# State-space stage: the feed-forward's up product read by ScalarE and multiplied on GpSimd for four of six blocks

## What was changed

For the first four blocks of the feed-forward, in the seven chunks whose back runs beside scans, ScalarE copies the up product from its bank into a new SBUF buffer (one unit or two after the product), and GpSimd multiplies it into ff, one unit later than VectorE did. The bank is free once it is copied. Blocks five and six, and the whole back of the last chunk, stay with VectorE. The semaphore that counted the products is split in two, one for each engine.

```diff
+BY_POOL = 4
-    "ffn_product": (30, 34, 40, 45, 49, 53), ...
+    "ffn_up": (29, 33, 39, 44), "ffn_product": (31, 35, 41, 46, 49, 53), ...
+        up = sb("up", [P, CH])
...
-            def back(u, c, q):
+            def back(u, c, q, alone=False):
+                for b in range(BY_POOL):
+                    if not alone and u == AT["ffn_product"][b]:
+
+                        pool.wait_ge(s_gu, c * FB + b + 1)
+                        pool.wait_ge(s_up, c * BY_POOL + b + 1)
+                        g.tensor_tensor(ff[:, b, :], ff[:, b, :], up[:, :], ALU.mult).then_inc(s_ff, 1)
...
+                    if not alone and b < BY_POOL and u == AT["ffn_up"][b]:
+                        act.wait_ge(s_fullK[1], c * K_USES + 3 + b)
+                        wait(act, s_ff, c * BY_POOL + b)
+                        a.activation(up[:, :], pK[1][:, :], ACT.Copy).then_inc(s_up, 1)
...
-                            used = c * FB + b - (1 if alone and b else 0)
-                            wait(pe, (s_gu, s_ff)[bank], used)
+                            if bank == 0:
+                                wait(pe, s_gu, c * FB + b - (1 if alone and b else 0))
+                            elif alone:
+                                wait(pe, s_ffd, c * (FB - BY_POOL) + b - (1 if b else 0))
+                            elif 0 < b <= BY_POOL:
+                                pe.wait_ge(s_up, c * BY_POOL + b)
+                            else:
+                                wait(pe, s_ffd, c * (FB - BY_POOL) + max(b - BY_POOL, 0))
...
-                            pe.wait_ge(s_ff, FB * (c + 1))
+                            if alone:
+                                pe.wait_ge(s_ffd, c * (FB - BY_POOL) + FB)
+                            else:
+                                pe.wait_ge(s_ff, BY_POOL * (c + 1))
+                                pe.wait_ge(s_ffd, (FB - BY_POOL) * (c + 1))
...
-                    if u == AT["ffn_product"][b]:
+                    if (alone or b >= BY_POOL) and u == AT["ffn_product"][b]:
                         dve.wait_ge(s_gu, n)
                         dve.wait_ge(s_fullK[1], c * K_USES + 3 + b)
-                        v_.tensor_tensor(ff[0:m, b, :], ff[0:m, b, :], back_bank(1, b, alone)[0:m, :], ALU.mult).then_inc(s_ff, 1)
+                        v_.tensor_tensor(ff[0:m, b, :], ff[0:m, b, :], back_bank(1, b, alone)[0:m, :], ALU.mult).then_inc(s_ffd, 1)
```

More of the change, by code:

```diff
@@ L775 @@
     "ffn_sigmoid": (28, 32, 38, 43, 47, 51), "ffn_gate": (29, 33, 39, 44, 48, 52),
-    "ffn_product": (30, 34, 40, 45, 49, 53), "down": (54, 55, 56, 57, 58, 59, 60, 61), "x2": (60, 63),
+    "ffn_up": (29, 33, 39, 44), "ffn_product": (31, 35, 41, 46, 49, 53), "down": (54, 55, 56, 57, 58, 59, 60, 61), "x2": (60, 63),
 }
@@ L949, in mamba @@
         s_gu = sem("gu")
+        s_up = sem("up")
+        s_ffd = sem("ffd")
         s_ff = sem("ff")
@@ L1151, in _ @@
             for u in range(UNITS):
-                back(u, CHUNKS - 1, 1)
+                back(u, CHUNKS - 1, 1, alone=True)
                 early(u)
```

## What the kernel has to compute

```python
y = jnp.einsum('bldn,bln->bld', h, Cm) + z * Dp          # h: the scan over time, 16 states x 512 channels
x = residual + jnp.einsum('ble,de->bld', ssm_out, out_proj_w)
hn = rmsnorm(x, ffn_norm_w)
ff = jnp.einsum('blh,dh->bld',
       jax.nn.silu(jnp.einsum('bld,hd->blh', hn, ffn_gate_w)) * jnp.einsum('bld,hd->blh', hn, ffn_up_w),
       ffn_down_w)                                        # hidden width 704: five blocks of 128 and one of 64
return x + ff
```

## The kernel as it stood

| what | value |
|---|---|
| median of 3 runs | 2454.95 us (2452.48 to 2456.09) |
| profiled execution | 2453.05 us, span 2451.0 us |
| VectorE (DVE) busy | 1398.9 us, 57% |
| GpSimd (POOL) busy | 1333.3 us, 54% |
| ScalarE (ACT) busy | 967.7 us, 39% |
| TensorE (PE) busy | 2206.2 us, 90% |
| scans on DVE, 512 of them | 650.6 us, 1275 ns each |
| weighted sums on DVE, 480 of them | 351.6 us, 733 ns each |
| scan inputs on POOL, 512 of them | 649.0 us, 1274 ns each |

### Its profile

The page is one execution under the profiler, slowest core; times in us unless marked ns, Lnnn a source line. Parts: engine busy times, 40 slices in busy tenths (PEclk is TensorE's granted clock), DMA queues, the critical chain, the costliest instruction groups (busy, mean ns, idle before and its releaser), DMA issues. The chain is left out here.

```text
span 2451.0 us, 31930 instructions
## 1 busy us (share of the span) xinstructions
PE 2206.2 (90%) x8668; PEld 1337.5 (55%) x8669; DVE 1398.9 (57%) x2059; ACT 967.7 (39%) x1779; POOL 1333.3 (54%) x1122
## 2 busy tenths in 40 slices
PE   6999999999657698888989898987799999999998
PEld 3555666666324455555555646464545556666664
DVE  5212222222169999999999999999734112222222
ACT  3111122221255576767667676755342112212211
POOL 1631444444246969697978878786301713444443
PEclk9999999999879799999999999998999999999999
DMA  5233222222201111111111111121312322222222
GB/s 201 93 106 117 45 45 44 46 43 45 70 27 44 44 40 48 44 48 44 32 62 30 62 31 52 31 78 31 103 43 95 118 85 43 43 45 45 43 45 34
DMA packets 93289, 143.75 MB, mean 59 GB/s; under 512 B 13776, under 2 KB 68752, under 8 KB 90736
## 3 DMA queue, kind: packets, MB, share of 16 engines
q1 hardware_dynamic: 61744, 104.82, 13.0%
q0 software_dynamic: 31424, 37.53, 9.4%
HBM read 102.18 MB, written 40.12 MB: 58 GB/s over the span
## 5 line engine op out<-in xcount | busy, mean ns | idle before, releaser
L1127 POOL TENSOR_TENSOR W<-W,b_Bn 128x512 f32<-128x512 f32 x512 | 649.0, 1274 | 258.6 <-DVE x_all L1568 210.4
L1568 DVE TENSOR_TENSOR_SCAN x_all<-b_dA,b_state,W 128x512 f32<-128x512 f32 x512 | 650.6, 1275 | 16.8 <-ACT b_dA L1280 10.4
L1335 PE MATMUL b_pH<-const,x_all 128*128 128x128 f32 x2048 | 332.0, 289 | 169.3 <-DVE W L1578 135.8
L1280 ACT ACTIVATE b_dA<-W,b_negA 128x512 f32<-128x512 f32 x512 | 351.8, 687 | 307.6 <-DVE x_all L1568 302.0
L1335 PEld LDWEIGHTS b_pH<-const,x_all 128*128 128x128 f32 x2048 | 249.3, 148 | 353.2 <-issue 157.3
L1578 DVE SCALAR_TENSOR_TENSOR W<-b_pH,b_C,W 128x512 f32<-128x512 f32 x480 | 351.6, 733 | 13.1 <-PE b_pH L1335 11.7
L340 POOL DMA_INDIRECT x<-a_ys,a_slot_ids x71 | 112.5, 1584 | 153.6 <-DVE a_ys L733 142.0
L340 POOL DMA_INDIRECT out<-c_ys,c_slot_ids x71 | 112.3, 1582 | 153.7 <-DVE c_ys L733 142.1
L701 DVE TENSOR_TENSOR c_hs<-c_sg,c_pU 128x512 f32<-128x512 f32 x71 | 48.8, 688 | 238.6 <-PE c_pU L485 238.6
L701 DVE TENSOR_TENSOR a_hs<-a_sg,a_pU 128x512 f32<-128x512 f32 x71 | 48.8, 688 | 236.5 <-PE a_pU L485 236.5
L332 POOL DMA_INDIRECT a_xs<-normed_a,a_slot_ids x71 | 69.4, 977 | 153.1 <-PE a_pX L476 151.9
(11 more groups left out here) (311 smaller groups left out, 3554.8 us busy)
## 6 DMA issues: line engine op xcount, KB each, us to landing
b_Bn<-b_rows SPq DMA_DIRECT2D x128, 256.0 KB, 3.3
W<-moe SPq DMA_DIRECT2D x18, 1536.0 KB, 7.6
W<-x SPq DMA_DIRECT2D x16, 512.0 KB, 4.2
x_all<-x SPq DMA_DIRECT2D x15, 512.0 KB, 8.6
normed_a<-a_xnb SPq DMA_DIRECT2D x8, 512.0 KB, 3.7
x<-a_ys SPq DMA_DIRECT2D x16, 256.0 KB, 2.1
out<-c_ys SPq DMA_DIRECT2D x16, 256.0 KB, 2.1
x<-W SPq DMA_DIRECT2D x7, 512.0 KB, 3.0
```

Of the source, the lines that this page charges most:

```text
L1127: g.tensor_tensor(dB[:, u % B_BUFS, :], dtz[:, q, k, :], Bn[:, n % 2, :], ALU.mult).then_inc(s_dB, 1)
L1280: a.activation(dA[u % A_BANKS][:, :], dt[:, q, k, :], ACT.Exp, scale=negA[:, k * N + n:k * N + n + 1]).then_inc(s_dA, 1)
L1335: last = t_.transpose(bank[:, i * P:(i + 1) * P], part, ident)
L1568: v_.tensor_tensor_scan(h[:, n % H_BUFS, k, :], dA[u % A_BANKS][:, :], dB[:, u % B_BUFS, :], initial=state[:, n, k:k + 1], op0=ALU.mult, o ...
```

## Timing with the edit

Run time stayed within half a per cent, down by 0.39%.

The changed kernel takes 2445.97 us (median of 6 runs, 2444.55 to 2447.39) against 2455.39 us (6 runs, 2452.48 to 2459.2): ratio 0.9961, 95% interval 0.9948 to 0.9974, so 9.4 us or 0.4% faster. The profiled execution took 2447.39 us, with a span of 2445.2 us; the span before was 2451.0, so the two traces are 5.8 us apart and not 9.4. (The busy digits shown before the change have DVE at nine tenths from slice 13 to 28 of 40, so the stretch in which VectorE is the busy engine is 16 slices long, not 21.)

What follows compares the result with a forecast made beforehand. The prediction took GpSimd's unbroken run to bound six of the seven chunks: -0.57 us each, -3.4 for six, and -2.4 for the seventh made -5.8, so 2449.1 us. Its range was 2445 to 2455, 8 in 10.

Steps and rivals of the forecast that it cites:

- VectorE's sequence is the path, and a product is worth 0.6 us on it: Where the change acts, VectorE runs almost without a gap; 28 products leave it, about 0.6 us each, 16.8 if all counted.
- GpSimd works without a pause from unit 43 to the input of scan 63, and six chunks have no slack there; the product at unit 46 adds 1.23 us: GpSimd's unbroken run, 33 instructions in 40.6 us, ends six chunks; three products gone before it give -1.8 us, product 46 +1.23.
- The product at unit 41 just fits into GpSimd's waits: GpSimd's product at unit 41 of a chunk should just fit in its waits of units 41 and 42.
- The rival in which it does not fit, 2460 us: Product 41 lengthens GpSimd's run too: +1.26 us a chunk, six +7.6, less 2.4; slower by over 0.2% was given 0.08.
- The fourth product's removal gives nothing, as the gate product at unit 48 waits for ScalarE: On VectorE, removing the fourth product gains nothing, since the next gate, unit 48, already waits for ScalarE.
- ScalarE's copies fall mostly in idle time, the one at unit 44 may take 0.3 us: ScalarE's copies mostly fill its idle time; the one at unit 44, between two busy stretches, may take 0.3 us VectorE can spare.
- 0.57 us for each of six chunks, 2.4 for the seventh, 5.8 together: Net -0.57 us a chunk, -3.4 for six; the seventh, without softplus beside it, keeps 4 x 0.6 = 2.4; together -5.8.
- 2449 us: Likeliest time of the whole changed kernel, 8 in 10 between 2445 and 2455 us.

## Review

### Why the prediction was right, and by how much it missed

The kernel became faster because 28 products of 0.59 us each left VectorE, which runs nearly without a gap in the state-space stage. It became faster by far less than their 16.5 us because GpSimd, which took them, was already the engine that five of the seven chunks end by, and its fourth product falls into a stretch of 40 us in which it never pauses. With that fourth product alone cut from 1.29 to 0.22 us, and everything else left as it was, chunks 1 to 7 were 12.3 us shorter than before the change instead of 6.0.

- *VectorE's sequence is the path, and a product is worth 0.6 us on it.* Right: the scans after units 30, 34 and 40 start 0.59, 1.19 and 1.78 us earlier in chunks 1 to 6.
- *GpSimd works without a pause from unit 43 to the input of scan 63, and six chunks have no slack there; the product at unit 46 adds 1.23 us.* Right for five of the six: in chunk 3 the kernel before was held by TensorE and not by GpSimd. GpSimd's softplus began 2.19 us earlier in chunk 2, the input of scan 63 only 0.98 us, and the 1.21 us between are this product. The way was partly another. Scans are held at unit 57 already, where ScalarE may not overwrite a softplus buffer before GpSimd has read it, with the next decay behind it. ScalarE's wait there grew from 0.99 to 1.74 us, and scans that were 1.45 us early before it were 0.76 early behind it.
- *The product at unit 41 just fits into GpSimd's waits.* Right: the two inputs behind it take 2.60 us against 2.50 back to back, so 0.1 us was left. The rival in which it does not fit, 2460 us, did not happen.
- *The fourth product's removal gives nothing, as the gate product at unit 48 waits for ScalarE.* Right: VectorE's wait there grew from 0.20 to 0.65 us and the scans, 2.03 us early before it, were 1.44 early after it. With three blocks moved instead of four, scan 49 came equally early, by 1.45 us.
- *ScalarE's copies fall mostly in idle time, the one at unit 44 may take 0.3 us.* The first part holds: with all four copies in place and the products back on VectorE, no scan up to unit 44 was more than 0.04 us late in chunks 1 to 6. The 0.3 is there, but its cause was not the copy: with three blocks moved there is no copy at unit 44, and scan 44 still waits 0.26 us. ScalarE's chain of four softplus and sigmoid pieces starts with scan 40, which only two of the products had made earlier, and gets hardly shorter (by 0.14 us in chunk 2).
- *0.57 us for each of six chunks, 2.4 for the seventh, 5.8 together.* Measured: 3.8 for the six and 2.2 for the seventh, 6.0 in both traces of the changed kernel. That the sum fits to 0.2 us is in part luck. Chunk 3 gave 1.1: it is the one of the six in which the kernel before already had TensorE at a granted clock of 0.62 in one 4 us stretch, with VectorE waiting 0.22 to 0.23 us for TensorE's transposes three times near the chunk's end. The seventh chunk gained 3.3 us from its unit 12 on, more than four products, and lost 1.0 in its first 12 units, where TensorE's granted clock was 0.51 and 0.64 in two stretches of 4 us instead of 1.00; the sum had a term for neither.
- *2449 us.* The range held, but the time was 2445.97 us, 3 us lower. What was mis-sized is the whole, not a term of it: the sum took every change to lie in the seven chunks, and they hold 6 us. The medians of all runs (2454.07 and 2445.52) are 8.6 us apart. In one trace of the changed kernel 1.7 of the missing microseconds lie behind the last scan (702.5 us instead of 704.2), in the other 0.2. This stretch varied from 702.2 to 705.5 us over the six traces, though it does the same operations in all of them. Where the rest comes from stays open.

What the prediction did not see is the bound behind GpSimd. With three blocks moved instead of four the kernel took 2441.69 us, 3.8 less than with four. It was expected to be 6 less, but in four of its six chunks TensorE's granted clock fell as the down product began, and TensorE's transposes then held VectorE to the end of the chunk, for about 1 us each (0.7 to 1.1 at the last scan, against chunk 1, which had no such fall), and for 0.5 to 0.6 more at the start of the next chunk. In the changed kernel such falls cost nothing up to the last scan, as GpSimd ended later still: chunks 2, 4 and 5, which had one, and chunks 1 and 6, which had none, all reach it 0.53 to 0.59 us early; only the start of the next chunk was 0.1 to 0.4 us longer behind such a fall.

### What to carry to other kernels

Before work moves to a less busy engine, look at that engine in the stretch where the work lands: the share over the stage (GpSimd had 259 us idle ahead of its scan inputs) says nothing where it runs 40 us without a pause. Move what falls before such a run and leave what falls inside it: here three of four products gave more than four (2441.69 against 2445.52 us). An operation costs the receiver its own price, which was 1.23 us on GpSimd against 0.59 on VectorE. The Trainium skill, "GPSIMD Engine Reference", section "Performance versus the Vector engine", puts a float32 two-input add of 2048 elements a partition at 1.96 times VectorE's time; the durations here, 1275 against 669 ns for a multiplication of 512, are near it with 1.9.

An experiment that puts one engine's work back must also put back where it reads. With the products on VectorE but read from the SBUF copy, the kernel took 2457.08 us against 2453.53, and it would be easy to call that the price of the copies; but GpSimd had become 0.41 to 0.47 us later in each of six chunks, by an instruction made slower by what VectorE read beside it.

### What the runs showed of the hardware

- TensorE's clock fell, near scan 55 of chunks 1 to 6, in the same chunks in both traces of the changed kernel (0.67, 0.58, 0.59 to 0.60 and 0.57 over 4 us in chunks 2 to 5, none in 1 and 6), but in others once a few tenths of a microsecond moved elsewhere: chunk 3 of the kernel before, chunks 2, 4, 5 and 6 with three blocks moved, chunks 4 and 5 with the fourth product cut to 8 columns, chunks 1, 2, 4 and 6 with the products back on VectorE. In all these 36 chunks TensorE has the same two idle gaps at this place (0.86 to 1.08 us and 1.18 to 1.21 us), and 19 of them have a fall: the gaps alone do not tell it.
- Such a fall was worth 0.8 to 0.9 us by the last scan of the chunk where nothing else held it, and 0.5 to 0.6 us more at the start of the next chunk: with the fourth product cut to 8 columns, chunks 1, 2 and 6 reached their last scan 1.62 to 1.67 us earlier than before the change, chunks 4 and 5 only 0.73 and 0.80.
- GpSimd's product of 128x512 took 1275 ns, started every 1.23 us; cut to 8 columns it took 0.22 us.
- GpSimd's instruction of 128x512 took 1.54 to 1.73 us instead of 1.27 in all 28 cases in which VectorE, beside it, multiplied two operands that both lie in SBUF. Beside VectorE's products, scans and sums with one operand in PSUM it took at most 1.36 us in chunks 1 to 7 of any trace.
